# One decoder layer on one core: the loops of VectorE and TensorE begin at another step of the same order

### What does this kernel compute?

```python
# self-attention: 16 heads of 32, 64 of the 256 keys kept for each query
q, k, v = heads(x @ Wq + bq), heads(x @ Wk + bk), heads(x @ Wv + bv)
scores = normalised(q) @ normalised(k).T / (sigmoid(x.mean(1) @ Wt + bt) + 0.5)
vals, idx = top_k(scores, 64)
attn = zeros.at[rows, idx].set(softmax(vals))
gate = sigmoid(x @ Wg + bg)
x = layernorm(x + gate * ((attn @ v) @ Wo + bo) + (1 - gate) * x)
# cross-attention over ctx (256 x 256), then a weighted sum of 8 adapters
x = layernorm(x + softmax((x @ xWq + xbq) @ (ctx @ xWk + xbk).T) @ (ctx @ xWv + xbv))
x = layernorm(x + x @ sum_k(weights[k] * W[ids[k]]).T + sum_k(weights[k] * b[ids[k]]))
```

### What does the change do?

VectorE's body now begins, behind `step.restart()`, with the threshold of section 0 of entry i (the search before it belongs to the body before) and the mixing of entry i-1. TensorE's body now begins with `attend` of section 2 and the four `turn_probs` of section 3 of entry i-1. The order of the work on both engines is what it was; which instruction is the first of the loop is another. In ScalarE's set-up two copies of cross-attention weights trade places with copies of queries; its loop is untouched.

```diff
@@ ScalarE, set-up
             keys_to_16(0, 0)
             take_queries(0, 0)
-            keep_cross_weights(8, 1)
             keys_to_16(0, 1)
             queries_to_16(0, 0)
+            keep_cross_weights(8, 1)
             take_key_moments(0)
             take_queries(0, 1)
+            queries_to_16(0, 1)
             keep_cross_weights(9, 2)
-            queries_to_16(0, 1)
             take_key_sums(0)
@@ TensorE, body, at its begin
+                if behind:
+                    pe.wait_ge(s_pt, at(i - 1, 16, 10))
+                    attend(i - 1, 2, 1 - p)
+                    pe.wait_ge(s_pt, at(i - 1, 16, 12))
+                    turn_probs(i - 1, 3, 0, 0)
+                    if where == "drain":
+                        pe.wait_ge(s_pt, at(i - 1, 16, 9))
+                    else:
+                        pe.wait_ge(s_v, at(i, 2, 2))
+                    turn_probs(i - 1, 3, 0, 1)
+                    pe.wait_ge(s_at, at(i - 1, 4, 3))
+                    turn_probs(i - 1, 3, 1, 0)
+                    pe.wait_ge(s_pt, at(i - 1, 16, 13))
+                    turn_probs(i - 1, 3, 1, 1)
                 if ahead:
@@ TensorE, body, at its end
                     pe.wait_ge(s_fl, at(i, 4, 4))
                     out_project(i, 0)
-                    pe.wait_ge(s_pt, at(i, 16, 10))
-                    attend(i, 2, p)
-                    pe.wait_ge(s_pt, at(i, 16, 12))
-                    turn_probs(i, 3, 0, 0)
-                    if where == "last":
-                        pe.wait_ge(s_pt, at(i, 16, 9))
-                    else:
-                        pe.wait_ge(s_v, at(i + 1, 2, 2))
-                    turn_probs(i, 3, 0, 1)
-                    pe.wait_ge(s_at, at(i, 4, 3))
-                    turn_probs(i, 3, 1, 0)
-                    pe.wait_ge(s_pt, at(i, 16, 13))
-                    turn_probs(i, 3, 1, 1)
@@ VectorE, body
                 step.restart()
+                if here:
+                    set_threshold(i, 0)
+                if behind:
+                    mixing(i - 1, 1 - p)
                 if ahead:
...
                     search(i + 1, 0, 0)
                     search(i + 1, 0, 1)
-                    set_threshold(i + 1, 0)
-                if here:
-                    mixing(i, p)
```

### What did one profiled run look like?

The page is one execution under the profiler, slowest core; times in us unless marked ns, Lnnn a source line. Parts: engine busy times, 40 slices in busy tenths (PEclk is TensorE's granted clock), DMA queues, the critical chain, the costliest instruction groups (busy, mean ns, idle before and its releaser), DMA issues. The chain is left out here.

```text
span 3287.7 us, 60208 instructions
## 1 busy us (share of the span) xinstructions
PE 2865.3 (87%) x16154; PEld 1585.4 (48%) x16154; DVE 2715.1 (83%) x10113; ACT 2123.0 (65%) x5970; POOL 1585.7 (48%) x2285
## 2 busy tenths in 40 slices
PE   6799999888898789988988998999988999889745
PEld 4455555444555345544544554555554455445433
DVE  5898988788888888878888897988978888888882
ACT  3677767666677556765766676766766676667631
POOL 3355545444455344554545454554544455445423
PEclk9899999999999899999999999999999999999977
DMA  6000000000000000000000000000000000000000
GB/s 220 8 17 24 24 25 24 22 5 24 24 24 22 4 24 25 24 22 17 11 24 24 25 21 24 6 24 25 24 25 21 18 11 24 24 24 15 11 11 13
DMA packets 43714, 80.63 MB, mean 25 GB/s; under 512 B 3914, under 2 KB 12106, under 8 KB 43186
## 3 DMA queue, kind: packets, MB, share of 16 engines
q1 hardware_dynamic: 41682, 69.18, 6.2%
q0 software_dynamic: 1504, 5.77, 0.5%
HBM read 58.16 MB, written 16.78 MB: 23 GB/s over the span
## 5 line engine op out<-in xcount | busy, mean ns | idle before, releaser
L523 POOL TENSOR_SCALAR probs<-probs,kept_inv 128x256 f32<-128x256 f32 x1024 | 474.9, 484 | 610.6 <-DVE kept_inv L1908 610.6
L790 ACT ACTIVATE scores<-score_ps,neg_guess 128x256 f32<-128x256 f32 x1024 | 397.9, 481 | 240.1 <-DVE kept_inv L1908 196.2
L1870 DVE SCALAR_TENSOR_TENSOR probs<-scores,threshold,probs 128x256 f32<-128x256 f32 x1011 | 434.4, 493 | 135.5 <-ACT unsure_n L816 105.2
L825 ACT ACTIVATE probsT<-work_ps 128x512 f32<-128x512 f32 x512 | 292.8, 597 | 199.4 <-PE work_ps L1124 167.3
L810 ACT ACTIVATE near<-scores 128x256 f32<-128x256 f32 x1024 | 411.3, 417 | 2.5 <-DVE nearest L1837 1.0
L1833 DVE MATCH_REPLACE8 near<-nearest,near 128x256 f32<-128x256 f32 x1024 | 407.0, 408 | 0.0
L1124 PE MATMUL work_ps<-ident,probs 128*128 128x128 f32 x2072 | 330.1, 295 | 70.4 <-POOL probs L523 36.6
L1829 DVE MAX8 nearest<-near 128x8 f32<-128x256 f32 x1024 | 358.3, 411 | 9.8 <-DVE near L1821 8.5
L1837 DVE MAX8 nearest<-near 128x8 f32<-128x256 f32 x1024 | 357.2, 410 | 0.0
L490 POOL TENSOR_TENSOR inv_norm<-sumsq,minus_half 128x32 f32<-128x32 f32 x64 | 351.1, 5486 | 5.3
L1821 DVE TENSOR_SCALAR near<-scores,flip 128x256 int32<-128x256 int32 x1024 | 307.0, 367 | 4.5
(11 more groups left out here) (173 smaller groups left out, 5326.4 us busy)
## 6 DMA issues: line engine op xcount, KB each, us to landing
x_in<-in_x_dram SPq DMA_DIRECT2D x32, 512.0 KB, 3.9
x_res<-in_x_dram SPq DMA_DIRECT2D x32, 512.0 KB, 3.5
out_dram<-rows SPq DMA_DIRECT2D x32, 512.0 KB, 3.0
c_sb<-in_ctx_dram SPq DMA_DIRECT2D x32, 256.0 KB, 2.7
rows<-in_L_ffn_W_dram SPq DMA_DIRECT2D x8, 512.0 KB, 4.9
gate_t<-in_L_ffn_W_dram SPq DMA_DIRECT2D x3, 512.0 KB, 3.4
v_sb<-in_L_ffn_W_dram SPq DMA_DIRECT2D x3, 512.0 KB, 4.2
w_q<-in_L_attn_Wq_dram POOLq DMA_DIRECT2D x1, 1024.0 KB, 10.1
```

The source lines that it names most:

```text
L523: pool.tensor_scalar(probs[:, s % 2, h, j], probs[:, s % 2, h, j], kept_inv[:, s % 2, n:n + 1], 1.0, ALU.mult, ALU.mult).then_inc(s_pr, 1)
L790: last = act.activation(scores[:, s % 2, h, j], score_ps[:, j, h], ACT.Identity, bias=neg_guess[:, t, n:n + 1])
L825: act.activation(probsT[:, h, 2 * a:2 * a + 2], W[BANK_TP[s][2 * h + a]][:].rearrange("p (h k n) -> p h k n", h=2, k=NT), ACT.Copy).then_i ...
L1870: step.mark(dve.scalar_tensor_tensor(out=probs[:, r, h, j], in0=scores[:, r, h, j], scalar=threshold[:, r, k:k + 1], in1=probs[:, r, h, j] ...
```

### How long did it take before?

| what | value |
|---|---|
| median of 3 runs | 3288.75 us |
| the profiled execution's own time | 3289.48 us |
| its span in the profile | 3287.7 us |
| mean granted TensorE clock, of full speed | 0.949 |
| TensorE busy (matmul) | 2865.3 us, 87% |
| VectorE busy | 2715.1 us, 83% |
| ScalarE busy | 2123.0 us, 65% |
| GpSimd busy | 1585.7 us, 48% |

### What was expected?

TensorE was taken to set the pace around the jump; about 9 us from its shorter gap, 0 to 8 us from VectorE and a few us from late probabilities summed to about 12 us: 3277 us, between 3253 and 3291.

### Faster or slower?

The kernel now needs 1.0% less time.

The kernel after takes 3255.66 us (median, 3251.51 to 3257.26), the kernel before beside it 3288.77 us. The ratio is 0.9897, with a 95% interval of 0.988 to 0.9915: about 33 us faster. A second measurement gave 3255.99 us and 0.9900 (0.9886 to 0.9914).

The account below looks back on a forecast made before the run.

Parts of the forecast that it names:

- That TensorE sets the pace around the jump: From one jump far into the next body TensorE's matmuls run almost without a gap, while VectorE waits for it several times.
- That TensorE's jump stays on the path and its gap shrinks by 0.7 us, 9 us in all: At TensorE's loop begin: no wait hides the jump, but long matmuls ahead shorten its gap, 0.7 us per jump, about 9 us.
- VectorE's share: VectorE's jump, moved ahead of the mixing, falls inside an existing wait; about 3 us per jump, mostly off the path: 0 to 8 us.
- The few microseconds from a jump that hides in the wait for late probabilities: Where section 3's probabilities come late, TensorE's jump also hides in that wait: a few us more.
- The way to a slower end: TensorE's gap ahead of transposes and ScalarE copies the old jump hid: 0.7 us at each of 13 jumps, about 3298 us.

### Why the forecast had the direction right and the size too small

**The main cause.** The kernel is 33 us faster because TensorE's jump back to the start of its loop no longer stops its array. With TensorE's loop begin moved alone the kernel took 3247.9 us, the kernel before beside it 3290.0 us, and the 13 idle pieces of 46.7 us were gone: 42 us less, of which VectorE's half of the change then gives some back; with VectorE's moved alone it took 3291.75 us, no gain. The branch formerly stood behind four transposes that had to wait for a ScalarE copy, so TensorE's stream reached it with about half a microsecond of work left. Now it stands behind nine matmuls that wait for nothing late, 4 us of work, and the jump runs beside them. With one of such a projection's four steps (0.9 us) ahead of the branch the gap was 2.45 us, with two 1.52 us, with all of them and the bias nothing: what is left of the gap is the jump less the queued work. Behind the four transposes it was 3.6 us, longer than that rule gives for their 0.5 us; this is open.

The Trainium skill, "Runtime: NRT & Kernel Launch", section on instruction fetch mechanics, says that a taken branch to a target outside the fetch window stalls until the target has been fetched. That agrees with a gap at each of the old jumps; no run here shows the fetch itself. The Trainium skill, "Advanced Engine Details and Errata", section on engine queue depths, gives TensorE a queue of 64 entries and VectorE one of 8. The trace agrees as far as it goes: TensorE's stream ran ahead of a projection of nine matmuls; how far it could go was not tried.

**That TensorE sets the pace around the jump: right for the kernel before.** VectorE's schedule got about 46 us shorter at its jump and its mixing (the first residual with its gate) when its loop begin was moved alone, and the time did not move. With both moves it waits 83.0 instead of 47.1 us for the cross scores that TensorE makes.

**That TensorE's jump stays on the path and its gap shrinks by 0.7 us, 9 us in all: the step that failed.** The gap shrank by all of its 3.6 us. The direction was named correctly, long matmuls in place of short transposes with the stream running ahead, but the size was taken from the spread between the three engines' gaps (2.1 to 3.6 us) instead of from the length of the work that is ahead of the branch, which stood in the trace: 3.70 us for eight matmuls and 0.39 us for the bias, more than the gap. So the term is 46.7 us and not 9.

**The clock: left out.** Behind 12 of the 13 old gaps TensorE's granted clock fell (at one of them to 0.59 in the 4.2 us that followed), so a jump cost more than its idle time. After the change TensorE is busy 14.3 us less for the same work. Shorter gaps cost less of this: with one step ahead of the branch and gaps of 2.1 to 2.6 us the matmuls behind were slow at 8 of 13 jumps, with two steps and gaps of 1.3 to 1.75 us at none.

**VectorE's share, forecast as a gain of 0 to 8 us: wrong in sign.** Its jump moved from behind the mixing to ahead of it. The mixing makes the first residual, which TensorE transposes; that wait grew from 60.8 to 90.0 us. TensorE's move without VectorE's was timed at 3245.65 us, beside 3255.99 us with both, so VectorE's half costs about 10 us once TensorE's jump is hidden; by itself it neither cost nor gained.

**The sum.** 46.7 us of idle time and 14.3 us of slower work, less 29.2 us of the longer wait for the first residual, is 31.8 us; the spans differ by 32.3 us. The forecast was 3277 us, between 3253 and 3291. That the measured 3255.66 us lies in this range, 2.7 us from its lower end, is luck: a gain forecast far too small and a cost forecast as a gain make up for each other in part. With TensorE's move alone the time, 3245.65 and 3247.9 us in two measurements, lies below the range.

**The few microseconds from a jump that hides in the wait for late probabilities: not there.** TensorE's waits for probabilities from GpSimd, of all sections together, are 36.6 us before and after; the jump was hidden without them.

**The way to a slower end, a gap ahead of a chain of transposes and ScalarE copies: not met.** Without a gap the chain did not hold TensorE up; it waits 0.34 us ahead of the transposes of `x`, what it waited (0.33 us) in a body without a jump before.

**What was left.** ScalarE's jump, 2.1 us, was still on the path. With ScalarE's loop begin moved into a wait of 3.35 us for TensorE the kernel took 3229.56 us, 26 us less, and together with VectorE's loop begin moved ahead of its wait for the cross scores 3207.37 us, 0.9754 of the kernel before. Six jumps instead of 13, by four bodies in a pass, then gave nothing measurable (3205.22 us), while on the kernel before they gave 44 us.

### What carries over to other kernels?

Look for the row with the releaser "issue" ahead of a loop's first instruction: its length times the jumps is what they cost that engine, and on TensorE slower matmuls behind it can come on top. What that is worth depends on the path: VectorE's 41.8 us, moved alone, gave nothing. Begin the loop where the engine has more work queued behind its last late wait than the jump is long, or just ahead of a wait that every pass has anyway, and not ahead of something that another engine is about to need. Each engine's begin can be chosen by itself, and a kernel whose time does not change when a pass holds twice the work, as here at 3207.37 and 3205.22 us, has its jumps hidden.

### What did the runs show of the hardware that was not expected?

A jump back cost 3.6 us on TensorE, 3.2 us on VectorE and 2.1 us on ScalarE where little was queued ahead of it. On TensorE 0.9 us more of queued matmuls, from one projection step to two, took 0.93 us off. On VectorE four MAX8 (1.39 us) ahead of the branch, in place of two short instructions of 0.30 us together, left 2.0 us of its 3.2 us. TensorE gaps of 2.1 to 2.6 us were followed by matmuls at the lower clock at 8 of 13 jumps (one of 2.17 us was, one of 2.62 us was not), gaps of 1.3 to 1.75 us at none of 13. Between these two kernels, which differ in one matmul step at each of 13 jumps, TensorE's busy time differs by 21.6 us.
